# Two groups' preparation and three half tables done before the last layer, and tables written in place

**Profiler page.** One profiled execution on the slowest core, in us unless ns is written; L12 is line 12 of the kernel. 1 busy time (PEld: TensorE's weight loads), 2 busy tenths in 40 slices (PEclk: granted clock), 3 DMA queues, 4 the chain that ended last, 5 costly groups with the idle time before them and its releaser, 6 DMA issues.

```text
span 710.2 us, 11535 instructions; the slowest of 8 cores (703.9 to 710.2 us)
## 1 busy us (share of the span) xinstructions
PE 642.7 (90%) x4556; PEld 461.2 (65%) x4556; DVE 565.6 (80%) x1015; ACT 577.5 (81%) x627; POOL 15.9 (2%) x29
## 2 busy tenths in 40 slices
PE   4688896878779999999999999999999997889995
PEld 3666574734358777777777777777777775645542
DVE  2797896789677887888788878887878886599994
ACT  4899984599759987887887878878878884899993
POOL 5100000000000000000000000000000001000000
PEclk9999999699999999999999999999999999789998
DMA  8994000000000000000000000000000000000001
GB/s 168 90 88 39 1 2 0 1 1 1 1 1 0 2 1 0 2 1 0 2 0 2 1 1 1 1 1 1 2 1 1 1 1 1 1 1 0 1 1 30
DMA packets 5141, 8.05 MB, mean 11 GB/s; under 512 B 2464, under 2 KB 2464, under 8 KB 4960
## 3 DMA queue, kind: packets, MB, share of 16 engines
q0 software_dynamic: 2304, 4.20, 7.1%
q1 hardware_dynamic: 2640, 2.66, 1.5%
q10 hardware_dynamic: 144, 0.46, 0.3%
HBM read 19.38 MB, written 0.52 MB: 28 GB/s over the span
## 4 chain that ended last, share of the span: by engine, by line
PE 56%; ACT 8%; DVE 7%; issue 2%; DVEq 0%
PE ps L857 17%; PE ps L840 17%; PE ps L820 8%; PE ps L821 8%; ACT probs L1209 3%; ACT probs L1212 2%; ACT probs_t L1216 2%; PE ps L870 2%; PE ps L1174 2%; DVE folded_in L1308 1%; DVE probs_t L1292 1%; DVE mixed L1308 1%; PE ps L337 1%; DVE probs L1019 1%; DVE feat_low L394 0%
## 5 line engine op out<-in xcount | busy, mean ns | idle before, releaser
L1030 DVE COPY turned<-ps 128x512 f32<-128x512 f32 x224 | 147.2, 687 | 61.9 <-PE ps L840 61.1
L857 PE MATMUL ps<-turned,node_bufs 128*64 128x256 f32 x1280 | 158.0, 390 | 3.9 <-ACT folded_in L951 3.9
L857 PEld LDWEIGHTS ps<-turned,node_bufs 128*64 128x64 f32 x1280 | 87.5, 138 | 53.2 <-issue 17.4
L820 PE MATMUL ps<-feat_high,query 128*128 128x512 f32 x256 | 107.1, 418 | 0.9 <-DVE query L452 0.3
L821 PE MATMUL ps<-feat_low,query 128*128 128x512 f32 x256 | 101.2, 395 | 0.0
L941 ACT ACTIVATE turned<-ps 128x512 f32<-128x512 f32 x96 | 56.3, 611 | 43.7 <-PE ps L840 43.7
L840 PE MATMUL ps<-ident,probs_t 128*128 128x128 f32 x688 | 90.1, 276 | 1.4 <-ACT probs_t L933 1.3
L840 PEld LDWEIGHTS ps<-ident,probs_t 128*128 128x128 f32 x688 | 76.4, 141 | 21.8 <-issue 9.2
L840 PE MATMUL ps<-ident,probs 128*128 128x128 f32 x592 | 79.8, 282 | 8.5 <-ACT probs L933 7.7
L933 ACT ACTIVATE probs_t<-probs_t 128x2048 f32<-128x2048 f32 x43 | 86.5, 2011 | 0.9
L840 PEld LDWEIGHTS ps<-ident,probs 128*128 128x128 f32 x592 | 68.0, 144 | 25.8 <-issue 13.0
(11 more groups left out here) (182 smaller groups left out, 914.7 us busy)
## 6 DMA issues: line engine op xcount, KB each, us to landing
mask<-in_adj POOLq DMA_DIRECT2D x16, 256.0 KB, 34.1
probs_t<-in_x_turned SPq DMA_DIRECT2D x1, 1024.0 KB, 10.4
node_bufs<-in_x SPq DMA_DIRECT2D x1, 512.0 KB, 15.6
out<-tmp_a SPq DMA_DIRECT2D x4, 128.0 KB, 2.1
kept_sb<-in_kept ACTq DMA_DIRECT2D x1, 454.0 KB, 5.6
tmp_a<-in_upper SPq DMA_DIRECT2D x1, 256.0 KB, 16.7
tmp_b<-in_lower SPq DMA_DIRECT2D x1, 161.0 KB, 6.4
tmp_b<-in_biases SPq DMA_DIRECT2D x1, 130.0 KB, 18.6
```

Of the source, the lines that this page charges most:

```text
L820: pe.matmul(ps[:, cols], own, feat_high[:, cols], start=True, stop=False)
L857: mm = pe.matmul(ps[half:half + D, O0:O0 + 2 * P], nodes[layer][:, j, :], turned[:, p % 2, j, :], start=(j < 2), stop=(j >= T - 2))
L1030: dve.tensor_copy(turned[:, p % 2, c * GROUP:(c + 1) * GROUP, n % 2 * P:(n % 2 + 1) * P], bank(r.at["turn", n, c]).rearrange("p (a b) -> p ...
```

**Old kernel.**

- time, median of 3: 712.32 us
- profiled execution, its own time: 712.04 us
- span of its slowest core (core 1): 710.2 us
- spans of the 8 cores: 703.9 to 710.2 us
- TensorE busy: 642.7 us, 90%
- VectorE busy: 565.6 us, 80%
- ScalarE busy: 577.5 us, 81%
- mean granted TensorE clock, core 1: 0.965

**Task.**

```python
def _L2_gnn_ref(x, edge_index, Wv, bv, Wq, bq, Wk, bk):      # four heads
    v, q, k = (jnp.einsum('bnd,hdo->bhno', x, W) + b[None, :, None, :] for W, b in ((Wv, bv), (Wq, bq), (Wk, bk)))
    scores = jax.nn.leaky_relu(jnp.einsum('bhno,bhmo->bhnm', q, k) / 8.0, 0.2)
    scores = scores + (-10000000000.0 * (1.0 - edge_index))[:, None, :, :]
    out = jnp.mean(jnp.einsum('bhnm,bhmo->bhno', jax.nn.softmax(scores, axis=-1), v), axis=1)
    return jax.nn.leaky_relu(out, 0.2)

def _L3_gnn_ref(x, adj, beta, bias):                          # cosine, softmax over columns
    norm2 = jnp.linalg.norm(x, ord=2, axis=2, keepdims=True)
    cos = beta * (jnp.einsum('bnd,bmd->bnm', x, x) / (jnp.einsum('bni,bmi->bnm', norm2, norm2) + bias))
    P = jax.nn.softmax(cos + (1.0 - adj.astype(x.dtype)) * -1000000000.0, axis=1)
    return jnp.einsum('bnm,bmd->bnd', P, x)

x = _layernorm(x + _L2_gnn_ref(x, adj, ...))
x = _layernorm(x + _L3_gnn_ref(x, adj, ...))
```

**Modification.** Three things. First, the preparation of groups 0 and 1 for the cosine layer stands inside steps 61 to 63 of the four-headed layer on every engine, and the rest of the hand-over between the two layers is written out by hand for each engine: group 2's first part ahead of the last fold on TensorE, and group 3's finish ahead of the preparation of groups 2 and 3 on VectorE. ScalarE's exponential of step 63 also moves ahead of the copies of step 62. Second, the first halves of the reciprocal tables of columns 0, 1 and 2 are made on ScalarE in step 63, between the finishing steps of group 2, and in the hand-over; the columns make only the second halves of these. Third, a table is written into the slot of its column and multiplied in place, with 6 slots in place of 4 slots and 2 table buffers. The norms' row moves to another buffer, and the norms' transposes use other PSUM banks.

```diff
@@ -134,7 +134,7 @@
         rows_over = [probs_t[:, 0:1, 0:N], free_turned[:, 0:2 * N].rearrange("p (k n) -> p k n", k=2)]
-        norm_cols = free_turned[:, 0:N]
+        norm_cols = probs[:, 2, 0:N]
         scaled = query[:, 0, :]
@@ -321,7 +321,7 @@
         def wide_bank(layer, g):
-            return bank({NODES: 2 + g, ATTEND: g, COSINE: 4 + g}.get(layer, 4 + g % 2))
+            return bank({NODES: 2 + g, ATTEND: g, COSINE: (2, 3, 6, 7)[g]}.get(layer, 4 + g % 2))
@@ -331,6 +331,12 @@
                     pe.wait_ge(row_sems[NODES].added, len(row_of[NODES].groups))
+                if layer == COSINE and g < 2:
+                    pe.wait_ge(row_sems[ATTEND].masked, row_of[ATTEND].steps * 2 - 1)
+                elif layer == COSINE:
+                    pe.wait_ge(prep_wide[layer], g - 1)
                 feats = features(layer, g)
@@ -343,6 +349,8 @@
                     pe.wait_ge(normed, g + 1)
+                    if g < 2:
+                        pe.wait_ge(row_sems[ATTEND].masked, row_of[ATTEND].steps * 2)
                     if g == 2:
@@ -375,6 +383,8 @@
                 if layer == COSINE:
+                    if g == 0:
+                        act.wait_ge(row_sems[ATTEND].turned, row_of[ATTEND].turned_with(2))
                     act.activation(norm_cols[:, group_cols(g)], over, ACT.Copy).then_inc(prep_wide[layer], 1)
@@ -625,6 +635,13 @@
+        EARLY = {61: ((0, 0), (0, 1)), 62: ((0, 2), (0, 3)), 63: ((1, 0), (1, 1), (1, 2), (1, 3))}
+        def prepare_beside(eng, layer, n, prepare):
+            if layer == ATTEND:
+                for g, f in EARLY.get(n, ()):
+                    prepare(eng, COSINE, g, f)
         def beside_done(layer, g):
@@ -650,11 +667,38 @@
         def pass_on(eng, layer, finish, prepare):
+            if layer == ATTEND:
+                return
             for g, preparing, f in between(layer):
...
                     prepare(eng, layer + 1, g, f)
+        def pass_on_tensor(pe):
+            prepare_tensor(pe, COSINE, 2, 2)
+            prepare_tensor(pe, COSINE, 3, 0)
+            prepare_tensor(pe, COSINE, 3, 2)
+        def pass_on_scalar(act):
+            prepare_scalar(act, COSINE, 2, 1)
+            half_reciprocal(act, 2)
+            finish_scalar(act, ATTEND, 3, 1)
+            finish_scalar(act, ATTEND, 3, 3)
+            prepare_scalar(act, COSINE, 2, 3)
+            prepare_scalar(act, COSINE, 3, 1)
+            prepare_scalar(act, COSINE, 3, 3)
+        def pass_on_vector(dve):
+            for f in (0, 2, 4):
+                finish_vector(dve, ATTEND, 3, f)
+            prepare_vector(dve, COSINE, 2, 1)
+            prepare_vector(dve, COSINE, 3, 1)
+        def pass_on_pool(pool):
+            finish_pool(pool, ATTEND, 3, 3)
@@ -719,6 +763,11 @@
                 return self.slot_and_lowest(n)[:, N:N + 1]
+            def turned_with(self, m):
+                last = max(n for n in range(self.steps) if n % SLOTS[self.layer] == m)
+                return (last + 1) * self.chunks
@@ -755,6 +804,21 @@
+        HALVES_BESIDE = 3
+        def half_reciprocal(act, n):
+            if n == 0:
+                act.wait_ge(prep_wide[COSINE], 2)
+            act.wait_ge(normed, 1)
+            act.wait_ge(row_sems[ATTEND].turned, row_of[ATTEND].turned_with(3 + n))
+            cols = slice(0, HALF)
+            act.activation(col_slot(COSINE, n)[:, cols], norm_cols[:, cols], ACT.Ln, bias=cos_cols[:, 1:2],
+                           scale=norms[:, n:n + 1]).then_inc(c_ln, 1)
+            act.wait_ge(c_ln, n + 1)
+            act.activation(col_slot(COSINE, n)[:, cols], col_slot(COSINE, n)[:, cols], ACT.Exp,
+                           scale=-1.0).then_inc(c_recip, 1)
         row_of = {layer: Rows(layer) for layer in (NODES, ATTEND)}
@@ -892,16 +956,17 @@
                     fold(r.folds_at(n))
+                prepare_beside(pe, layer, n, prepare_tensor)
                 if n >= 2:
...
                 product(r.steps // 2 - 1, range(half * T // 2, (half + 1) * T // 2))
+            if heads:
+                prepare_tensor(pe, COSINE, 2, 0)
             fold(len(r.groups) - 1)
-        LATE = 2
@@ -969,8 +1034,7 @@
                 copy_query(n - 1)
-                early = heads and n < r.steps - LATE
-                if early:
+                if heads:
                     exp(n + 1)
@@ -978,8 +1042,9 @@
                     evacuate(n, c)
-                if heads and not early:
-                    exp(n + 1)
+                prepare_beside(act, layer, n, prepare_scalar)
+                if heads and n == r.steps - 1:
+                    half_reciprocal(act, 0)
                 if n == r.steps - 1:
@@ -987,7 +1052,12 @@
                     finish_scalar(act, layer, g, f)
-            beside_last(act, layer, finish_scalar)
+            if heads:
+                finish_scalar(act, layer, 2, 1)
+                half_reciprocal(act, 1)
+                finish_scalar(act, layer, 2, 3)
+            else:
+                beside_last(act, layer, finish_scalar)
             copy_product(r.steps // 2 - 1)
@@ -1087,6 +1157,7 @@
                     finish_vector(dve, layer, g, f)
+                prepare_beside(dve, layer, n, prepare_vector)
             beside_last(dve, layer, finish_vector)
@@ -1122,13 +1193,15 @@
         BY_DVE = (1, 5, 9, 13)
-        COL_SLOTS = {LINE: 9, COSINE: 4}
+        COL_SLOTS = {LINE: 9, COSINE: 6}
         BENDS_AHEAD = 3
...
                 return probs_t[:, m, 0:N]
+            if layer == COSINE:
+                return probs[:, m - GROUP, 0:N]
             if m < GROUP + 3:
@@ -1137,9 +1210,6 @@
                 eng.wait_ge(col_sems[layer].product, n - COL_SLOTS[layer] + 1)
-        def recip(n):
-            return probs[:, n % 2, 0:N]
@@ -1203,13 +1273,13 @@
                     return
-                if n >= 2:
-                    act.wait_ge(s.used, (n - 1) * 2)
-                cols = slice(0, HALF if n in INVERTED else N)
-                act.activation(recip(n)[:, cols], norm_cols[:, cols], ACT.Ln, bias=cos_cols[:, 1:2],
+                await_slot(act, COSINE, n)
+                cols = slice(HALF if n < HALVES_BESIDE else 0, HALF if n in INVERTED else N)
+                items = col_slot(COSINE, n)[:, cols]
+                act.activation(items, norm_cols[:, cols], ACT.Ln, bias=cos_cols[:, 1:2],
                                scale=norms[:, n:n + 1]).then_inc(c_ln, 1)
-                act.wait_ge(c_ln, n + 1)
-                act.activation(recip(n)[:, cols], recip(n)[:, cols], ACT.Exp, scale=-1.0).then_inc(c_recip, 1)
+                act.wait_ge(c_ln, HALVES_BESIDE + n + 1)
+                act.activation(items, items, ACT.Exp, scale=-1.0).then_inc(c_recip, 1)
@@ -1217,7 +1287,11 @@
-            prepared(act, layer)
+            if cosine:
+                act.wait_ge(prep_wide[COSINE], G)
+                act.wait_ge(normed, G)
+            else:
+                prepared(act, layer)
             if cosine:
@@ -1276,16 +1350,14 @@
                 first = -HIGHEST
-                if hf == 0:
-                    dve.wait_ge(c_recip, n + 1)
-                    await_slot(dve, COSINE, n)
-                else:
+                dve.wait_ge(c_recip, n + 1 if hf == 0 and n < HALVES_BESIDE else HALVES_BESIDE + n + 1)
+                if hf == 1:
                     dve.wait_ge(s.used, 2 * n + 1)
...
                 cols = slice(hf * HALF, (hf + 1) * HALF)
-                factor = recip(n)[:, cols]
+                factor = col_slot(COSINE, n)[:, cols]
                 if hf == 1 and n in INVERTED:
...
@@ each engine's loop over the layers, here TensorE's @@
                     pass_on(pe, layer, finish_tensor, prepare_tensor)
+                    if layer == ATTEND:
+                        pass_on_tensor(pe)
...
```

More of the change, by code:

```diff
@@ L1362, in _ @@
                     pass_on(pool, layer, finish_pool, None)
+                    if layer == ATTEND:
+                        pass_on_pool(pool)
             @block.tensor
@@ L1378, in _ @@
                     pass_on(act, layer, finish_scalar, prepare_scalar)
+                    if layer == ATTEND:
+                        pass_on_scalar(act)
             @block.vector
@@ L1386, in _ @@
                     pass_on(dve, layer, finish_vector, prepare_vector)
+                    if layer == ATTEND:
+                        pass_on_vector(dve)
 def kernel(x, adj, L0_gnn_W, L0_gnn_a, L0_gnn_W_res, L0_gnn_gamma, L0_gnn_beta, L1_gnn_W1, L1_gnn_b1, L1_gnn_a1,
```

**After the run.** Change in run time: +1.2%.

The changed kernel took 721.64 us (median of 4 runs, 719.75 to 723.11) against 713.18 us of the kernel before beside it (median of 4): a ratio of 1.0119, 95% interval 1.0101 to 1.0136. It is 8.5 us slower.

A forecast was written before the change was run, and what follows sets the result against it. Bound alternates: TensorE before the last product, then ScalarE and later VectorE in the columns. Columns starting about 4.2 us later, less 2.4 gained, gave +1.8, shaded to +1.3: 713.6 us, range 709.3 to 717.0.

The forecast's parts named there:

- The alternation of limits: Before the four-headed layer's last product TensorE works 12.44 of 12.9 us; the last layer's columns are ScalarE-bound first, VectorE-bound later.
- the two groups' transposes: End of the four-headed layer: transposes 1.97 us and norms about 0.9 more, 2.9 us added on full TensorE.
- ScalarE serves in order: Group 0's preparation awaits new transposes; bend, root and 2 us exponential precede the fold's product copy: TensorE idles about 2.4 us.
- The half table ahead of the product copy: Table 0's half stands ahead of the copy releasing the four-headed layer's last product: about 1.5 us more.
- The freed scaling of group 3: Hand-over: no longer behind groups 0 and 1's preparation, group 3's scaling follows the fold 2.9 us sooner.
- The columns were to be 2.4 us shorter: Last layer: ScalarE sheds three half tables of about 2.2 us each, gaining 2.4 us, near VectorE's floor.
- VectorE's first item: Start of the columns: it waits only for TensorE's first scores, about 2.9 us instead of 4.3 us.
- The shading from +1.8 to +1.3 us: Whole kernel: net loss lowered from +1.8 to +1.3 us, since ScalarE waits may partly overlap idle time.
- The forecast way in which it would end faster: TensorE hides both waits, freed scaling returns the 2.9 us, columns' gain stands: about 709.8 us; chance of over 0.3% faster 0.29.

**Why the prediction was wrong.**

The main cause of the measured 8.5 us: at the end of the four-headed layer ScalarE's queue stood in an order that made TensorE wait 3.14 us for a small copy, and behind that wait, on seven of the eight cores, TensorE's clock was at 1.2 GHz, for some 6 us on the slowest. The changed kernel is 1.19% slower than the kernel before; with the exponential of the last step alone put back behind that copy it was 0.53% slower (715.52 us), and with ScalarE's early preparation moved behind its bend (the leaky ReLU) of step 63 as well 0.31% (714.91 us). The two orders together were thus worth 6.3 of the 8.5 us.

The prediction forecast 713.6 us, at most 717.0; 721.64 was measured. Its steps:

1. The alternation of limits was right. TensorE was full ahead of the last product, and the two groups' transposes, forecast at 2.9 us, cost about 3.1 us there (0.9 of nodes and 0.6 of norms for the first group, 1.6 for the second).

2. That ScalarE serves in order, and that this would hold TensorE up, was right in kind. The prediction had TensorE wait 2.4 us at the fold, for the product copy behind the 2 us exponential. It waited 3.14 us, and one instruction group earlier: the copy of a transposed chunk stood in the same queue behind that product copy, and it frees the PSUM bank that the next transposes need. The Trainium skill, "PSUM — Partial Sum Buffer", section "Engine vs sequencer instructions", has ScalarE's queue as strictly first in, first out; the trace agrees: preparation, bend, root, exponential and the two copies ran in the order of the program, from 584.81 to 590.46.

3. The step that failed: the prediction counted a wait as its own length. It had no term for TensorE's clock. Behind the 3.14 us of idle time the granted clock was 0.50, the fold took 1.81 us instead of 1.08 and half a product 3.47 us instead of 1.95; on most cores this came to about 3 us. One core had the same wait without the lower clock, and its last product started 1.6 to 3.3 us sooner than on the others. With the idle time filled by 24 useless transposes of 2.8 us, the half product took 1.95 us again and the last product started 3.1 us sooner, which makes it the idle time and not the load. On two of the eight cores the clock fell at the last product as well or instead (5.36 us and not 3.67). This term alone was not the whole miss: with the wait filled the kernel still took 718.96 us, above 717.0.

4. The half table ahead of the product copy was forecast at 1.5 us and cost 1.45 (a wait of 2.03 us where it was 0.58; without the early halves 0.57). The freed scaling of group 3 was forecast to give back 2.9 us, where the rows it went by have 2.5 (603.27 less 600.76); last fold to columns became 2.6 us shorter.

5. The columns were to be 2.4 us shorter and were 1.0. The waits for tables did go (5.4 us in three waits before, none of note behind the change), but waits for scores took most of their place: VectorE's first item waited 3.2 us for them, forecast at 2.9, and its second 0.95 us, with TensorE at half clock (512 columns in 0.63 us, 0.39 later). In three waits VectorE waited 4.4 us for scores, where it had waited 1.0 in one, and in all it stayed idle for 5.3 us of 85.3 instead of 6.6 of 86.3. All three early halves together are worth 1.1 us there (84.9 against 86.0 us, with ScalarE's order mended).

6. The shading from +1.8 to +1.3 us, for overlaps, went the wrong way. With the measured stages the sum is 4.5 + 6.1 + 0.3 - 2.6 - 1.0 = +7.3 us (stage medians; +7.4 by the cores' sums), of 8.5 measured with an interval of 7.2 to 9.7. Of the 6.0 us between this and the +1.3 forecast, about 3 are the clock, 1.4 the columns, 0.7 the length of the wait, 0.5 the shading, and the rest steps 1 and 4. The forecast way in which it would end faster, TensorE hiding both waits, did not happen.

A side of the cause that only the runs could show: the early exponential costs much less alone. In the kernel before it made a wait of 1.05 us, the clock stayed up behind it, and the time was 715.03 us against 712.82 (0.15% to 0.50% slower). Together with the preparation, which had already pushed ScalarE's queue back, the wait tripled and the clock went with it. With the exponential back and the preparation behind the bend the kernel took 714.91 us, and without the early halves as well 713.51 (0.01% to 0.36% slower than before). So even well ordered, work moved onto a full TensorE came out even at best: about 3 us paid ahead of the last product, about 2.6 got back behind it. No run takes back the tables written in place or the early preparation alone.

What stays open is about 1 us of the 8.5, which the sum above leaves; it is within the interval, and cores differ by several us ahead of step 58. One part of it can be the very end of the columns, which the prediction did not consider and the sum leaves out: their last product, behind a TensorE wait of 2.3 to 2.5 us, took 7.1 us at a lower clock on all eight cores of the changed kernel, and on one of eight before, where the other seven took 5.4. The slowest core before was that one, so how much of the 1.7 us reaches the measured time is not shown, nor whether the change or chance made it more frequent: with the early exponential alone, and the wait at the 2.28 us of before, it was six cores of eight, and without the early halves, with the wait at the 2.47 us of the changed kernel, two of eight.

**What to carry to other kernels.**

When work is slipped into an engine that serves in order, look for every small instruction behind it that frees a buffer for the full engine, not only for the ones on the known chain: here a 0.6 us copy behind a 2 us exponential held TensorE. Price a wait of TensorE at its own length and add what the lower clock may cost behind it: here 3 us behind a wait of 3.14 on most of the cores, and 1.7 us behind one of 2.03 on some. Before moving work ahead of a stage boundary, see whether the engine that must do it has room there: here TensorE was busy for 12.6 of the 13.1 us ahead of the last product, and the idle time of ScalarE beside it (6.3 us) bought nothing.

**What the runs showed of the hardware.**

- The granted clock fell behind rather short idle times of TensorE, and not on every core: behind 3.14 us on 7 of 8 in the changed kernel, and on 8 of 8 without the early halves; behind 2.03 us the last product took 5.36 us (granted clock 0.68 over it) on 2 of 8 cores in the changed kernel, on 7 of 8 cores with the exponential put back, on 3 of 8 with the wait filled, on 3 of 8 with both orders mended, and on none of 8 where the wait was 0.57 us. Waits of 1.05 and 1.16 us were never followed by a slow half product. Behind 2.47 us the last product of the columns took about 7 us instead of 5.4 on all 8 cores of five kernels and on 2 of 8 of a sixth, and behind 2.28 us on 1 of 8 before and on 6 of 8 with the exponential early. So the length of the wait alone does not decide it: the cores of one execution, each running the same program on its own graph, are with and without the loss.
- A ScalarE exponential of 2048 columns holds whatever stands behind it for 2.0 us, and a transposed chunk's copy takes 0.6; with three PSUM banks in turn, one such copy late is enough to stop TensorE within a step.
